# A bulk reload that waits for one signal fewer

**Profiler page.** The page is one execution under the profiler, slowest core; times in us unless marked ns, Lnnn a source line. Parts: engine busy times, 40 slices in busy tenths (PEclk is TensorE's granted clock), DMA queues, the critical chain, the costliest instruction groups (busy, mean ns, idle before and its releaser), DMA issues. The chain is left out here.

```text
span 1013.3 us, 11196 instructions
## 1 busy us (share of the span) xinstructions
PE 953.7 (94%) x4330; PEld 671.4 (66%) x4331; DVE 521.2 (51%) x822; ACT 210.9 (21%) x349; POOL 66.9 (7%) x111
## 2 busy tenths in 40 slices
PE   7999999999799999999999999999999995699995
PEld 7565666765465587787877555778778783565553
DVE  2779765652677866334341565464846615222222
ACT  4110222221353442131300002203113000122220
POOL 1110000000000000000000100000000000222311
PEclk9999999999899999999999999999999998599999
DMA  9974300000402124000000594741302213724330
GB/s 284 348 228 93 2 1 1 1 1 28 170 24 89 54 87 154 1 32 19 12 32 16 193 349 170 239 150 45 93 16 77 62 31 122 280 91 125 122 96 30
DMA packets 42880, 100.54 MB, mean 99 GB/s; under 512 B 8004, under 2 KB 18745, under 8 KB 42576
## 3 DMA queue, kind: packets, MB, share of 16 engines
q1 hardware_dynamic: 31360, 63.25, 20.2%
q0 software_dynamic: 4688, 20.87, 6.2%
q10 hardware_dynamic: 6784, 15.75, 4.4%
HBM read 76.59 MB, written 30.15 MB: 105 GB/s over the span
## 5 line engine op out<-in xcount | busy, mean ns | idle before, releaser
L144 PE MATMUL ps<-mem 128*125 128x384 f32 (+1 forms) x960 | 326.3, 492 | 4.6 <-ACT mem L1165 1.8
L144 PEld LDWEIGHTS ps<-mem 128*125 128x125 f32 x960 | 176.1, 188 | 123.2 <-issue 9.8
L954 PE MATMUL ps<-mem 125*128 125x250 f32 x1200 | 255.4, 374 | 2.0 <-DVE mem L1356 1.1
L954 PEld LDWEIGHTS ps<-mem 125*128 125x128 f32 x1200 | 227.2, 189 | 30.7 <-DVE mem L1356 1.7
L972 PE MATMUL ps<-mem 128*125 128x384 f32 x480 | 157.3, 486 | 0.7 <-ACT mem L1161 0.7
L972 PEld LDWEIGHTS ps<-mem 128*125 128x125 f32 x480 | 88.8, 187 | 63.5 <-ACT mem L1161 1.0
L899 DVE SCALAR_TENSOR_TENSOR mem<-mem 125x2500 f32<-125x2500 f32 x10 | 27.6, 2762 | 99.7 <-PE ps L954 99.2
L879 ACT ACTIVATE mem<-mem,es 125x250 f32<-125x250 f32 x100 | 42.8, 493 | 129.0 <-issue 41.6
L1784 PE MATMUL ps<-mem 128*128 x156 | 52.1, 490 | 1.3 <-ACT mem L1637 0.7
L1765 PE MATMUL ps<-mem 128*128 x156 | 51.6, 485 | 0.6 <-issue 0.6
L456 DVE TENSOR_TENSOR mem<-mem 128x2560 f16<-128x2560 f16 (+1 forms) x50 | 50.9, 1077 | 0.0
(11 more groups left out here) (208 smaller groups left out, 786.3 us busy)
## 6 DMA issues: line engine op xcount, KB each, us to landing
mem<-L_ffn_W SPq DMA_DIRECT2D x8, 1152.0 KB, 10.7
mem<-L_gnn_W SPq DMA_DIRECT2D x3, 2304.0 KB, 21.1
x_d<-mem ACTq DMA_DIRECT2D x10, 384.0 KB, 2.3
xa_d<-mem ACTq DMA_DIRECT2D x10, 384.0 KB, 5.1
mem<-x_d POOLq DMA_DIRECT2D x5, 768.0 KB, 10.4
mem<-xa_d SPq DMA_DIRECT2D x10, 384.0 KB, 4.1
mT_d<-mem SPq DMA_DIRECT2D x10, 375.0 KB, 2.7
mem<-mT_d SPq DMA_DIRECT2D x10, 375.0 KB, 6.8
```

What stands on the lines that cost most here:

```text
L144: last = nc.tensor.matmul(ps[:R, bank + a, 0:HALF + a * more], lhs[:, k, :], w[:, k, a * HALF:(a + 1) * HALF + a * more], start=(k == 0), ...
L954: last = nc.tensor.matmul(ps[:, n, k % 2 * 2 * R:(k % 2 + 1) * 2 * R], x_all[:R, j, k * P:(k + 1) * P], att[:R, j, :], start=(j == 0), sto ...
```

**Old kernel.**

| what | value |
|---|---|
| median of 3 runs | 1018.39 us (1016.67 to 1018.75) |
| profiled execution, own time | 1015.01 us |
| its span | 1013.3 us |
| TensorE (PE) matmul busy | 953.7 us, 94% |
| VectorE (DVE) busy | 521.2 us, 51% |
| ScalarE (ACT) busy | 210.9 us, 21% |
| GpSimd (POOL) busy | 66.9 us, 7% |
| mean granted TensorE clock | 0.978 of full speed |

**Reference program.**

```python
xn = layernorm(x)
h  = relu(gat(xn, W1, ...))          # graph attention, layer one
x  = x + gat(h, W2, ...) + mix(xn)   # layer two, and a linear-attention mixer
x  = x + ffn(layernorm(x))           # feed-forward, each node through its best of four experts

def gat(x, W, a_src, a_dst, b):
    h = x @ W
    e = leaky_relu((h @ a_src)[src] + (h @ a_dst)[dst])
    w = exp(e - segment_max(e, dst)[dst])
    return segment_sum(h[src] * (w / z[dst])[:, None], dst) + b    # z: segment_sum(w, dst)
```

**Modification.** One wait in GpSimd's instruction stream is taken out. The reload of `x_all` had waited for two things ahead of its per-tile stores: all L954 matmuls of layer one (`g1.y_mm`), which read the old `x_all`, and the row of layer two's source scores (`g2.row_s_ld`). The second wait is gone. The waits for the stores of each pair of tiles stay, and so does the wait for all the scores (`es4`) ahead of the load of `W2`.

```diff
             def _(pool):
                 nc.gpsimd.memset(kvb, 0.0).then_inc(kv_z, 1)
                 pool.wait_ge(g1.y_mm, 3 * B)
-                pool.wait_ge(g2.row_s_ld, 16)
                 for b in range(B):
                     for u in range(2):
                         pool.wait_ge(x2_st[u], 16 * (b + 1))
```

**Outcome.** Run time stayed within half a per cent, up by 0.25%.

The kernel became slightly slower: median 1019.9 us (1017.62 to 1021.66, 20 runs) against 1017.22 us (1013.87 to 1018.87, 20 runs) of before, ratio 1.0025 with a 95% interval of 1.0016 to 1.0034, which is 1.6 to 3.5 us. The range held the time; the forecast of no change did not hold, and the outcome, slower by over 0.2%, had been given a chance of 0.13. The profiled execution after has a span of 1016.4 us, TensorE busy for 956.7 us, a mean granted clock of 0.975.

A forecast was written before the change was run, and what follows sets the result against it. TensorE was taken to bound the stage from layer one's end to layer two's first matmul. The reload's earlier start gains zero and a row 3 us late costs nothing, so no change: 1018.2 us, range 1016.0 to 1020.5.

The forecast's parts named there:

- The range: Time of the whole kernel after the change: 1016.0 to 1020.5 us around the forecast of 1018.2 us.
- the forecast of no change: Whole kernel: 1018.2 us; chances 0.77 within 0.2%, 0.10 faster and 0.13 slower by over 0.2%.
- the slack: Columns done on VectorE at 594.77 us, transposed on TensorE at 599.11: 4.3 us spare, about as much for the additions.
- Nobody waits for the reload: Layer two's start: reload and W2 there by 603 us, needed at 639.98; 31 us earlier, about 37 spare, gain zero.
- The prediction named the collision: Score row's store and load, 569 to 575.29 us: the fifth transfer and W2, 3 MB, fly then and may delay it.
- a row late by 3 us costs nothing: Score row ahead of the columns and additions: a delay of 3 us fits in the 4.3 us spare.
- The case of "7 us or more": Score row later by 7 us or more: each further microsecond stalls mixer tiles; with 3 us lost, 1021.4 us.
- the columns' store might land about a microsecond sooner: After 599.11 us: store and row load maybe a microsecond or so sooner; TensorE waits only some 0.2 us there.

**Why the prediction was wrong.**

**Main cause.** Taking out the wait let two bulk transfers, the reload's fifth (768 KB) and W2 (2304 KB), run just while layer two's source scores make their small trip through DRAM and back. That trip grew from 6.33 to 12.17 us, 5.84 us more, and the slack behind it was 4.72 us. VectorE's search for the largest scores started late, the mixer addition queued behind its first two searches came late, and TensorE, which bounds the stage, idled 1.13 us ahead of its fourth mixer tile and 0.43 us at the columns; the stage from layer one's last product to layer two's first grew by 1.70 us. With the row's wait put back ahead of W2 alone, and all five reload transfers still early, the trip took 6.87 us, the stage 94.45 us (94.92 before, 96.62 after the change) and the kernel 0.9988 of before (0.9977 to 0.9998).

**What held.** Nobody waits for the reload. In the changed kernel TensorE comes to layer two at 639.44 us, some 60 us after W2 has landed, and its release there is still the last mixer addition, with 1.10 us of idle time, in both traces. So there was no gain from the early start, as forecast.

**What held, second: the slack.** The prediction put it at 4.3 us at the columns, and "about as much" at the additions. At the fourth tile the trace of before gives 4.72 us: the 48 matmuls ahead of that tile start at 568.47 us and take 15.64 us, to 584.11; the addition that releases it ends at 579.24; and TensorE follows such an addition by 0.15 us (582.86 to 583.01 in the trace after). With a row later than 4.72 us, TensorE idles for the rest: 5.84 us late in the changed kernel gives 1.12 (1.13 measured); 9.07 late, with the row loaded three times and no bulk transfer beside it, gives 4.35 (4.35 measured, 4.4 expected ahead of that run). With 3.26 us, W2 alone early, it should not idle there and does not, and the time is 0.9998 of before (0.9986 to 1.0010).

**The step that failed: the size of the delay.** The prediction named the collision and then wrote that a row late by 3 us costs nothing. The mechanism held, but the 3 us were an assumption with no row behind them, and the row was 5.84 us late. By the prediction's own slack of 4.3 us that costs some 1.5 us, close to the 1.70 us that the stage lost. The store of 4.9 KB went from 1.24 to 4.93 us until the load could be issued, the load from 5.09 to 7.24 us until the search began: 3.69 and 2.15 us more. A hint lay in the trace of before: the columns' store, 9.8 KB, was issued at 600.09 us while the same W2 load was still in flight (to about 602.4 us), and took 3.84 us until its load was issued. Put in the row's place, that figure alone is 2.6 us of delay in the store, and the load had to share the engines as well. The case of "7 us or more" was named as the strongest way to slower; the slack was used up at less, and a delay between 4.3 and 7 us had no case of its own.

The page "DMA: Bandwidth & Descriptors" of the Trainium skill (section "Queues, rings and completion order") says that each DMA engine goes round robin among the queues with work, a packet at a time. The traces fit this, though they do not show the order inside one engine: the row's store landed by 571.66 us, ahead of W2, which had been issued 1.7 us before it and landed at about 565.05 + 11.4 = 576.5 us; the small store on another queue was not kept out, but it was slowed, from 1.24 to 4.93 us.

**A term that was too small to matter here, but was seen.** The forecast said that the columns' store might land about a microsecond sooner. With W2 alone held back until the row was there, the columns' store took 2.29 us in place of 3.84, TensorE's wait of 0.23 us behind it was gone, and the stage was 0.47 us shorter than before. The changed kernel has this gain as well: its 120 matmuls behind the columns took 38.94 us without that wait. So the late row cost 96.62 − 94.45 = 2.17 us, and the loss of 1.70 us is what is left after the gain.

**What is not settled.** The trace accounts for 1.70 us of the measured loss of 1.6 to 3.5 us. The profiled spans differ by 3.1 us, but the rest of that pair lies outside the stage: layer one's last product began 2.24 us earlier after the change, and from layer two to the end took 376.96 us in place of 373.3. That second part does not look like the change's: in the five kernels of the experiments it took 376.2 to 377.0 us, also where the reload still waits for the row and where the kernel was no slower, so 373.3 is the odd one. In that profile the granted clock came back sooner in a later stage (0.93 on average from 880 to 900 us, against 0.83 after the change). Whether anything beyond 1.70 us belongs to the change, the runs don't tell.

**What to carry to other kernels.**

A wait that looks needless may be what keeps a bulk transfer off a small, latency-bound trip through DRAM. Before a bulk load is released earlier, look at which small transfers fly in its new window, take their delay under load from a place in the trace where it already happens, and compare it with the slack behind them. If the load itself has tens of microseconds to spare, let it wait for the small trip: here one such wait ahead of W2 was enough, and the rest of the reload could go early.

**What was not expected of the hardware.**

The 4.9 KB store, with W2 and the reload's fifth transfer (3 MB) in flight beside it, took four times as long (1.24 to 4.93 us) until the load behind it could be issued, while the 625 KB row load grew only from 5.09 to 7.24 us: the smaller of the two suffered more in proportion. Beside W2 alone the store took 4.73 us, and beside the fifth transfer alone 2.40.

A single idle gap of TensorE cost more than its length. With the row loaded three times it was idle for 4.35 us; the granted clock was then, as a share of full speed, 0.63 from 588 to 590 us and 0.52 from 590 to 592, near the lower of its two levels (1.2 of 2.4 GHz), and back at 1.00 by 592. The two tiles of 48 matmuls behind the gap took 17.41 us, where 48 take 15.64 at the full clock: about 1.8 us on top. A gap of 3.82 us, with the row loaded twice, did the same: the clock was 0.50 from 621 to 623 us, and the 72 matmuls behind it took 25.15 us where 23.46 were enough before. The changed kernel's gap of 1.13 us left the clock at 1.00.
